# A table search and the carries between edge lists moved from single gathers to TensorE, in a kernel of eight stages

### What is the reference?

```python
src = jnp.concatenate([edge_index[0], loops])
dst = jnp.concatenate([edge_index[1], loops])
e = jax.nn.leaky_relu(a_src[src] + a_dst[dst], negative_slope=0.2)
e_max = jax.ops.segment_max(e, dst, num_segments=M)
ee = jnp.exp(e - e_max[dst])
denom = jax.ops.segment_sum(ee, dst, num_segments=M)
alpha = ee / (denom[dst] + 1e-16)
msg = h[src] * alpha[:, :, None]
agg = jax.ops.segment_sum(msg, dst, num_segments=M)
```

### What does the change do?

It makes five edits.

1. **First search level.** The table in DRAM, its 128 gathers and `blocks_vector` go. Eleven small operations on VectorE split the first key of every block (64 per partition) into two parts that bf16 holds exactly (`sub_tab`). PE shifts them down by one partition, VectorE takes the difference (`sub_step`), and PE multiplies the 0/1 matrix `below` (one round of eight compares) with the differences, two parts, 64 columns, 16 blocks of tokens in each of eight strips. The sum is each bound's row of keys, in PSUM; VectorE compares it with the bound, adds up, and has the block. The next norm begins behind that.
2. **Second level.** Its 128 gathers start behind this, before stage 0 and not after it.
3. **Lists.** 8 gathers of 256 keys per partition replace 32 of 64. A list can then hold keys of its neighbour, so `lists_vector` masks by a column number (`col_iota`, made by POOL after stage 0).
4. **First rows ahead.** POOL issues the 64 row gathers of windows 0 and 1 before it waits for the table of segments and gathers `a_dst_e`; the loop begins with window pair 1.
5. **Carries.** The DRAM table and 64 gathers go. PE spreads each token's list number over the partitions, VectorE compares it with the partition number (0/1 matrix `list_of`, 16 compares), and PE multiplies it with `carry`, split in three bf16 parts, 192 matmuls. ScalarE copies the result to `tok_carry`.

```diff
@@ graph_tensor
+            pe.wait_ge(S("places"), 1)
+            pe.wait_ge(S("chan"), at(3, "chan") + 8)
+            nc.tensor.transpose(bank[3][0:NT, 0:P], part_f[:, :], ident[:, :]).then_inc(S("s3_lists_t"), 1)
+            for q in range(16):
+                pe.wait_ge(S("s3_list_rows"), 1)
+                if q >= 4:
+                    pe.wait_ge(S("s3_list_of"), q - 3)
+                nc.tensor.matmul(bank[4 + q % 4][:, :], ones_b[0:NT, :], list_rows[:, q * 512:(q + 1) * 512], start=True, stop=True).then_inc(S("s3_list_t"), 1)
...
+            pe.wait_ge(S("s3_list_of"), 16)
+            pe.wait_ge(S("s3_carry"), 1)
+            for q in range(4):
+                for T in range(16 * q, 16 * q + 16):
+                    for i in range(3):
+                        m = nc.tensor.matmul(bank[4 + q][:, T % 16 * ACC:(T % 16 + 1) * ACC], list_of[:, T * P:(T + 1) * P], carry_b[:, i, :], start=(i == 0), stop=(i == 2))
+                m.then_inc(S("s3_carried_t"), 1)
@@ graph_scalar
+            for q in range(4):
+                a.wait_ge(S("s3_carried_t"), q + 1)
+                nc.scalar.copy(tok_carry[:, 16 * q:16 * q + 16, :], bank[4 + q][:, 0:16 * ACC].rearrange("p (t f) -> p t f", f=ACC)).then_inc(S("s3_tok_carry"), 1)
@@ lists_vector
-            v.wait_ge(S("list_in"), 16 * (NW // 2))
+            v.wait_ge(S("list_in"), 16 * 8)
+            v.wait_ge(S("col_iota"), 1)
...
+            link(v.scalar_tensor_tensor(same[:, :], col_iota, span[:, 0:1], same[:, :], ALU.is_lt, ALU.mult))
@@ places_vector
-            link(v.tensor_scalar(list_f, list_w, span[:, 0:1], float(1 - NW // 2 * P), ALU.add, ALU.add))
-            link(v.tensor_scalar(list_m, list_w, span[:, 1:2], None, ALU.is_lt))
-            link(v.tensor_tensor(list_f, list_f, list_m, ALU.mult))
-            link(v.tensor_scalar(list_i, list_f, float(NW // 2 * P - 1), None, ALU.add))
+            link(v.tensor_scalar(list_f, list_r, span[:, 0:1], None, ALU.add))
+            link(v.tensor_scalar(list_i, list_f, float(2 * WIN), None, ALU.mult))
...
-            link(v.tensor_copy(part_i[:, :], part_f[:, :]))
@@ graph_vector
             v.sem_inc(S("s3_tok"), 1)
+            v.wait_ge(S("s3_lists_t"), 1)
+            link(v.tensor_tensor(list_rows.rearrange("t (u p) -> t u p", p=P), bank[3][0:NT, 0:P].unsqueeze(1).broadcast_to([NT, NT, P]),
+                                 ident[0:NT, 0:NT].unsqueeze(2).broadcast_to([NT, NT, P]), ALU.mult))
+            v.sem_inc(S("s3_list_rows"), 1)
+            for q in range(16):
+                v.wait_ge(S("s3_list_t"), q + 1)
+                v.tensor_scalar(list_of[:, q * 512:(q + 1) * 512], bank[4 + q % 4][:, :], iota_p, None, ALU.is_equal).then_inc(S("s3_list_of"), 1)
             v.wait_ge(S("s3_prev_dst"), 16)
...
+            for i in range(3):
+                link(v.tensor_copy(carry_b[:, i, :], carry[:, :]))
+                if i < 2:
+                    link(v.tensor_tensor(carry[:, :], carry[:, :], carry_b[:, i, :], ALU.subtract))
             v.sem_inc(S("s3_carry"), 1)
@@ graph_sync
-            sp.wait_ge(S("s3_carry"), 1)
-            sp.dma_start(carry_d, carry[:, :]).then_inc(S("s3_carry_ready"), 16)
@@ graph_pool
             g.wait_ge(S("s3_idx_all"), 1)
+            for b in range(2):
+                g.wait_ge(S("s3_idx"), b + 1)
+                g.sem_inc(S("s3_pool_go"), 1)
+                for c in range(WIN):
+                    g.indirect_dma_start(out=rows[:, b, c, :], out_offset=None, in_=row_d[:, :], in_offset=at(idx_ring[:, b, c:c + 1])).then_inc(s_gath[b], 16)
             g.wait_ge(S("s3_starts_in"), 16)
             g.indirect_dma_start(out=a_dst_e[:, 0, :], out_offset=None, in_=adst_d[:, :], in_offset=at(first_i[:, 0:1])).then_inc(S("s3_adst"), 16)
             pairs = pairs_in_use(g)
-            with g.Fori(0, NW // 2) as i:
+            with g.Fori(1, NW // 2) as i:
...
-            g.wait_ge(S("s3_carry_ready"), 16)
-            for T in range(NT):
-                g.indirect_dma_start(out=tok_carry[:, T, :], out_offset=None, in_=carry_d[:, :], in_offset=at(part_i[:, T:T + 1])).then_inc(S("s3_tok_carry"), 16)
@@ sort_pool
-            for n in range(NB):
-                g.indirect_dma_start(out=blocks[:, n, :], out_offset=None, in_=sub_d[:, :], in_offset=at(found_i[:, n:n + 1])).then_inc(S("subs_in"), 16)
             g.wait_ge(S("block_found"), 1)
             for n in range(NB):
                 g.indirect_dma_start(out=blocks[:, n, :], out_offset=None, in_=sorted_d[:, :], in_offset=at(found_i[:, n:n + 1])).then_inc(S("block_in"), 16)
+            g.wait_ge(*done(0))
+            g.iota(col_iota, pattern=[[1, EPP]], base=0, channel_multiplier=0, allow_small_or_imprecise_dtypes=True).then_inc(S("col_iota"), 1)
             g.wait_ge(S("list_at"), 1)
-            rows64 = sorted_d.rearrange("(n a) s -> n (a s)", a=2)
-            for w in range(NW // 2):
-                g.indirect_dma_start(out=sorted_e[:, 2 * WIN * w:2 * WIN * (w + 1)].bitcast(F32), out_offset=None, in_=rows64, in_offset=at(list_i[:, w:w + 1])).then_inc(S("list_in"), 16)
+            runs = sorted_d.rearrange("n s -> (n s)").rearrange("(e o) -> e o", o=1)
+            for w in range(8):
+                g.indirect_dma_start(out=sorted_e[:, 8 * WIN * w:8 * WIN * (w + 1)].bitcast(F32), out_offset=None, in_=runs, in_offset=at(list_i[:, w:w + 1])).then_inc(S("list_in"), 16)
@@ sort_tensor
+            pe.wait_ge(S("sub_made"), 1)
+            nc.tensor.matmul(bank[7][:, 0:P], shift_down, sub_tab[:, :, :].rearrange("p i n -> p (i n)"), start=True, stop=True).then_inc(S("sub_shifted"), 1)
+            pe.wait_ge(S("sub_step"), 1)
+            for c in range(8):
+                pe.wait_ge(S("below"), c + 1)
+                if c >= 3:
+                    pe.wait_ge(S("subs_read"), c - 2)
+                for t in range(16):
+                    at = (2 * c) % 6 * 512 + t * 64
+                    for i in range(2):
+                        m = nc.tensor.matmul(psum[:, at:at + 64], below[:, c, t * P:(t + 1) * P], sub_step[:, i, :], start=(i == 0), stop=(i == 1))
+                m.then_inc(S("below_t"), 1)
@@ sort_vector
+            for c in range(8):
+                v.tensor_scalar(below[:, c, :], iota_d[:, :], first_b[:, c:c + 1], None, ALU.is_gt).then_inc(S("below"), 1)
+                if c == 0:
+                    v.wait_ge(S("sub_shifted"), 1)
+                    link(v.tensor_tensor(sub_step[:, :, :], sub_tab[:, :, :], bank[7][:, 0:P].rearrange("p (i n) -> p i n", i=2), ALU.subtract))
+                    v.sem_inc(S("sub_step"), 1)
+            for c in range(8):
+                part = slice(16 * c, 16 * c + 16)
+                subs = psum[:, (2 * c) % 6 * 512:(2 * c) % 6 * 512 + 1024].rearrange("p (t n) -> p t n", n=64)
+                v.wait_ge(S("below_t"), c + 1)
+                link(v.tensor_tensor(sub_lt[:, :, :], subs[:, :, 1:64], bound_d[:, part].unsqueeze(2).broadcast_to([P, 16, 63]), ALU.is_lt))
+                link(v.tensor_reduce(counted[:, part], sub_lt[:, :, :], AX, ALU.add))
+                link(v.scalar_tensor_tensor(found[:, part], subs[:, :, 0], 64.0, counted[:, part], ALU.mult, ALU.add))
+                v.sem_inc(S("subs_read"), 1)
+            link(v.tensor_copy(found_i, found))
...
+            v.sem_inc(S("block_found"), 1)
-        def blocks_vector(v, link):
-            v.wait_ge(S("subs_in"), 16 * NB)
-            count_before(v, link)
...
```

More of the change, by code:

```diff
@@ L208, in program @@
         list_w = spare(NW // 2)
[L209 to L211 removed]
+        list_r = spare(8)
+        list_f = spare(8)
+        list_i = spare(8, I32)
         has = spare(NT)
@@ L317, in program @@
         s_yout = [sem("s_sums_out0"), sem("s_sums_out1")]
-        sorted_d, sub_d, start_d, row_d, adst_d, sums_d, carry_d = (scratch[n] for n in ("sorted", "sub", "start", "row", "adst", "sums", "carry"))
+        sorted_d, start_d, row_d, adst_d, sums_d = (scratch[n] for n in ("sorted", "start", "row", "adst", "sums"))
         n_w = n_chan[:, :].rearrange("w (t p c) -> w t p c", p=2, c=C)
@@ L1197, in pairs_in_use @@
             return eng.value_load(pairs_i[0:1, 0:1], min_val=1, max_val=NW // 2)
+        col_iota = chan_mem[:, TOK // 2:TOK // 2 + EPP]
+        list_of = chan_mem[:, TOK // 2:TOK].bitcast(BF16)
+        list_rows = n_tok[0:NT, :, :].rearrange("p t c -> p (t c)").bitcast(BF16)
         def graph_tensor(pe):
@@ L1676, in sort_tensor @@
                     n += 1
-            for s in range(2):
-                for c in range(8):
-                    pe.wait_ge(S("below"), 8 * s + c + 1)
-                    for t in range(16):
-                        m = nc.tensor.matmul(bank[4 + s][:, 16 * c + t:16 * c + t + 1], below[:, c, t * P:(t + 1) * P], ones_b[:, 0:1], start=True, stop=True)
-                    m.then_inc(S("below_t"), 1)
+            pe.wait_ge(S("sub_made"), 1)
[10 more added lines that the diff above has]
+                m.then_inc(S("below_t"), 1)
         def sort_scalar(a):
```

(16 more changed lines are left out.)

52 lines of the change are left out of this document (25 added, 27 removed).

### What does the profiler show before the change?

One profiled execution on the slowest core, in us unless ns is written; L12 is line 12 of the kernel. 1 busy time (PEld: TensorE's weight loads), 2 busy tenths in 40 slices (PEclk: granted clock), 3 DMA queues, 4 the chain that ended last, 5 costly groups with the idle time before them and its releaser, 6 DMA issues.

```text
span 3324.5 us, 19951 instructions
## 1 busy us (share of the span) xinstructions
PE 1495.6 (45%) x6343; PEld 723.3 (22%) x6343; DVE 1537.7 (46%) x2633; ACT 543.1 (16%) x854; POOL 1030.8 (31%) x1088
## 2 busy tenths in 40 slices
PE   0012126865482000000000000569986999789969
PEld 0011111731142000000000000126455222154443
DVE  8999992362645222222222202664335555620055
ACT  0000001042111000000000000323112555410033
POOL 0000007677033677777777575000000000000000
PEclk6555555567695555555555555777985999889979
DMA  9000003200046111111111111010000000000000
GB/s 401 9 0 0 0 14 38 16 12 13 7 13 14 52 13 18 18 22 18 18 18 18 16 10 8 1 20 0 0 1 3 0 1 1 5 0 0 0 0 26
DMA packets 77912, 68.70 MB, mean 21 GB/s; under 512 B 54192, under 2 KB 71424, under 8 KB 75392
## 3 DMA queue, kind: packets, MB, share of 16 engines
q1 hardware_dynamic: 44000, 54.65, 5.9%
q0 software_dynamic: 33824, 12.91, 5.4%
HBM read 24.84 MB, written 40.55 MB: 20 GB/s over the span
## 4 chain that ended last, share of the span: by engine, by line
PE 34%; POOL 29%; DVE 22%; issue 12%; ACT 1%; DMA 1%; POOLq 0%; DVEq 0%; SPq 0%
POOL rows L1520 16%; PE bank L836 12%; DVE keys L1765 11%; PE bank L512 6%; PE bank L554 6%; POOL keys L1642 4%; POOL keys L1645 4%; POOL tok_end L1525 2%; POOL tok_carry L1528 2%; POOL scratch_start L1507 2%; PE bank L536 1%; PE bank L475 1%; PE bank L983 1%; DVE n_tok L392 1%; DVE mean L390 1%
## 5 line engine op out<-in xcount | busy, mean ns | idle before, releaser
L1520 POOL DMA_INDIRECT rows<-scratch_row,idx_ring x576 | 559.5, 971 | 176.0 <-issue 176.0
L746 DVE TENSOR_TENSOR hid<-hid,bank 128x512 f32<-128x512 f32 (+1 forms) x320 | 273.7, 897 | 272.1 <-PE bank L536 271.2
L1206 PE MATMUL bank<-ident,last 128*20 128x128 f32 x3 | 0.8, 410 | 872.5 <-DVEq L1388 872.5
L512 PE MATMUL bank<-n_chan,weights_odd 64*128 64x512 f32 x896 | 273.2, 695 | 195.0 <-ACT hid L623 194.5
L1765 DVE TENSOR_TENSOR keys<-keys 128x1024 f32<-128x1024 f32 (+1 forms) x388 | 353.5, 952 | 7.5
L623 ACT ACTIVATE hid<-bank,weights_odd 128x512 f32<-128x512 f32 x448 | 282.8, 684 | 247.3 <-PE bank L512 246.7
L1642 POOL DMA_INDIRECT keys<-scratch_sub,weights_odd x128 | 125.2, 978 | 525.4 <-DVEq L1807 482.8
L554 PE MATMUL bank<-hid,weights_odd 128*64 128x512 f32 x896 | 247.0, 633 | 0.5 <-DVE hid L746 0.5
L1346 DVE TENSOR_TENSOR keys<-rows,a_dst_e 128x128 f32<-128x128 f32 x18 | 5.4, 301 | 499.5 <-DMA rows<-scratch_row,idx_ring 499.5
L836 PE MATMUL bank<-image,diag 128*128 128x512 f32 x512 | 223.5, 595 | 1.4 <-DVE image L808 1.4
L1674 PE MATMUL bank<-ident,keys 128*128 128x128 f32 x224 | 55.1, 427 | 370.3 <-DVEq L1733 370.3
(11 more groups left out here) (398 smaller groups left out, 2243.0 us busy)
## 6 DMA issues: line engine op xcount, KB each, us to landing
scratch_sums<-n_tok SPq DMA_DIRECT2D x12, 2048.0 KB, 36.1
rows<-scratch_row,idx_ring POOLq DMA_INDIRECT x576
scratch_sums<-sums SPq DMA_DIRECT2D x18, 384.0 KB, 2.3
scratch_start<-n_tok SPq DMA_DIRECT2D x2, 2048.0 KB, 9.2
a_dst_e<-scratch_start SPq DMA_DIRECT2D x1, 4096.0 KB, 12.1
keys<-scratch_sorted,weights_odd POOLq DMA_INDIRECT x160, 2.3
n_chan<-in_x SPq DMA_DIRECT2D x1, 2048.0 KB, 8.1
edge_i<-in_L_ffn_edge_index SPq DMA_DIRECT2D x1, 2048.0 KB, 12.9
```

Source lines behind the costliest of these rows:

```text
L512: nc.tensor.matmul(bank[(2 * i + b) % 4][:, :], w1[h, k * P:(k + 1) * P], n_pair[h, n * 512:(n + 1) * 512], start=True, stop=True).then_in ...
L746: v.tensor_tensor(blocks, blocks, bank[4 + b][:, :].unsqueeze(1).broadcast_to([P, KS, 512]), ALU.mult).then_inc(S("scaled"), 1)
L1520: g.indirect_dma_start(out=rows[:, b, c, :], out_offset=None, in_=row_d[:, :], in_offset=at(idx_ring[:, b, c:c + 1])).then_inc(s_gath[b], 16)
```

### How long did it take before?

| | us |
|---|---|
| median of three runs | 3332.15 (3328.79 to 3335.55) |
| the profiled execution | 3326.34 |
| its span, first to last instruction | 3324.5 |
| PE busy | 1495.6 (45%) |
| VectorE busy | 1537.7 (46%) |
| ScalarE busy | 543.1 (16%) |
| POOL busy | 1030.8 (31%) |
| mean granted clock of TensorE | 0.667 of full speed |

### What was expected?

Bound: engines waiting until a group's last gather lands. Terms 14.4 - 15.4 - 46.7 - 2 - 0.7 + 5 - 80.3 = -125.7 bring 3326.34 to 3200.6 us; with the median 5.8 higher, forecast 3206, range 3186 to 3228.

### What happened to the run time?

The edit saved 3.8% of the run time.

| | before | after |
|---|---|---|
| median of four runs each, us | 3331.08 (3328.79 to 3335.55) | 3204.35 (3200.77 to 3213.97) |
| ratio, 95% interval | | 0.962 (0.960 to 0.965) |
| span of the profiled execution | 3324.5 | 3205.9 |

Faster by 127 us; forecast were 3206 and a range of 3186 to 3228. The two profiled spans differ by 118.6 us, less than the medians, since the profiled execution of before (3326.34) lay 5 under its median and that of after (3207.62) 3 above. The norms on VectorE (line 390, now 394) mark where each stage starts and divide the difference; the right column is the prediction's.

What follows compares the result with a forecast made beforehand.

Steps and rivals of the forecast that it cites:

- Head, +14.4: Start to stage 0's norm: first search level by PE, strips mostly VectorE's time; 14.4 us longer, range +11 to +18.
- Stage 0, -15.4: Stage 0: the first level's 128 gathers, the wait for them and `blocks_vector` go; 15.4 us less.
- Stage 1, -46.7 - 2: Stage 1: VectorE's whole wait for the second level's gathers goes, 46.7 us; 2 us more from the clock.
- The clock's -2: Stage 1: a PE stop of about 6 us costs less low clock than 53.12; -2 us, range -7 to +4.
- Lists: List reads: eight gathers take 52 us, hidden with 29 us cover; `col_iota` pass nothing, at most +2.3; small operations -0.7.
- the places: Three small VectorE operations fewer where PE waits while VectorE computes places: 0.7 us less.
- The rival that they are cut into 4-byte pieces: List reads: 262,144 pieces of 4 bytes need 490 to 980 us, whole time 3610 to 4100; chance 0.04.
- Rows ahead, +5: Stage 3: `a_dst_e` gather behind 64 row gathers, POOL idle 33 us before the 65th; 5 us more, range +3 to +8.
- Carries, -80.3: Stage 3's end: VectorE waits only for the `tok_end` gathers, no longer for 64 `tok_carry` gathers; 80.3 us less.
- the rival "clock": Later stages shift, with more or fewer low-clock stretches; three either way give 3196 or 3216; chance 0.15 each way.

Runs made afterwards that it cites:

- the version with two pieces: The kernel after the change with stage 1's `ends_vector` cut into two pieces, two steps of the stage's loop apart; one time, 3203.27 us.

### Why was the prediction right?

- **Head, +14.4.** +13.3 by the norms, of which 0.55 are the sort's, which ended later. The term was put together rightly: VectorE sets the strips' pace. A strip takes 2.80 us and not 2.95 (signal and links 0.2 instead of 0.25; the parts listed add up to 2.93). PE took 1.87 us a strip where I had 2.4, with bounds of 1.2 and 3.6. The Trainium skill, TensorE: Matmul & The Clock Gate, section LDWEIGHTS, gives 107 ns for a load of 128 columns. The trace doesn't agree: 1.87/32 = 58 ns for load and matmul together (482.16 us, granted clock 0.50), and the measurement decides.
- **Stage 0, -15.4.** -16.5. The wait and `blocks_vector` went, as reckoned; the 1.1 us more I did not trace.
- **Stage 1, -46.7 - 2.** This is the step that was off: -41.3. The 46.7 is right: from norm to the resumed multiply it is 45.7 shorter (131.76 against 177.45), the missing 1.0 for the most part the iota on POOL beside the norm, where a VectorE instruction of 0.17 us took 1.33 (I had named 0 to 2.3). The clock's -2 measured +4.4 behind the stop (43.54 us against 39.13). Little of that is a property of the change: nine executions of this code scatter by 10 us, their mean is 171.3, and by that the term would be +1.4. The -2 stood on the thought that a stop of 6 us costs less low clock than one of 53. In before PE stood through 50 of the 64.9 us at 0.50 from 798.0 on, so only 14.6 of them slowed work; in after 17.4 did, of 20.5 from 796.2 on, and 6.8 more from 823.5 on. That is 9.6 us more at the low level behind the stop, and 4.4 us. Its range of -7 to +4 was too narrow for what single executions do.
- **Lists.** The transfer is hidden, as said. The pass over the iota took the place of the wait of 2.58 for PE, of which 0.22 is left (994.14); that was luck in part, since in seven of ten traces with the pass PE was early and it cost 2.3 us, the bound that I had named. Whether the places won their 0.7 can't be told (stage 2 above). Wrong was the way: 52 us of transfer at the old 20 GB/s. That rate belongs to the 23 old gathers that read one row in DRAM with all partitions, and they are gone; each gather of 1 KB landed 2.7 us after its issue. The rival that they are cut into 4-byte pieces is out by that row. The Trainium skill, DMA: Bandwidth & Descriptors, section Why a DMA increments its semaphore by 16 and not by 1, has one descriptor for a contiguous run of the last dim; on the side in DRAM as the kernel indexes it that is one element, and it was not so here.
- **Rows ahead, +5.** +5.2 after the scatters, by the mechanism named: the gather behind 64 rows, and 33.05 us of idling on POOL for the forecast 33. Undone, it gave 4.9 back.
- **Carries, -80.3.** -80.28, the best of the terms, since it was a count of gathers times a measured step with nothing hidden by it.
- **Later stages.** -3.5 in stage 4, +3.2 in 5 and 6, and +2.7 behind the merge in stage 3. Unchanged code: stage 4 took between 312.7 and 320.9 us in the thirteen traces. That is the size of the rival "clock", in small pieces of both signs; I did not trace what sets each.

The sum -125.7 stands against -118.6 in the profiled executions; most of the 7 us between them is the clock's term (-2 against +4.4). The median lay within 2 us of the forecast, which was luck in part: the stage that was mis-sized is one whose length differs by 10 us from execution to execution.

### What carries over to other kernels?

When work is put ahead of a wait on an in-order queue, look at what stood right behind the wait, since all of it moves back: here one gather behind 64 others cost 5 us, behind 11 it won 13. If gathers run beside long VectorE scans, cut the scans, since one gather passes for each. Before a low transfer rate is put down to the size of the pieces, look at the addresses: padding that gives every partition one and the same row can be what is slow. Price a stall by the count of what it waits for, and leave the clock out of the terms and in the range: a stage's length varies with the granted clock more (10 us in 170) than many edits move it.

### What was unexpected of the hardware?

- A GpSimd gather that starts beside a VectorE scan with two SBUF inputs is held until the scan ends, however long it is: one gather for each scan, 4.46 us apart beside scans of 4.43, and 1.31 apart beside scans of 1.23 to 1.29. The scans aren't held.
- 32 KB in a gather of 256 bytes a partition landed after 2.4 to 2.9 us while each partition had its own rows, the DMA engines 0.15 busy at 27 GB/s. Where all 128 partitions read one row it took 3.8 to 13.6 us, 0.92 busy at 20 GB/s. Gathers of 1 KB a partition, each with its own place: 0.38 busy at 107 GB/s, landing after 2.7 us.
- TensorE's granted clock fell to 0.50 (1.2 GHz) 38 times in stage 1 of twelve kernels, each time 1.8 to 5.0 us after PE had begun a stop of 1.5 us or more, and often while it was at work again (785 to 795 us in the version with two pieces, behind a stop that ended at 783.89). Not every short stop brings a fall, and which ones do differs from execution to execution of the same code.
